# A graph layer on one core: the first 240 chunks packed apart, and layer norm of x moved into group 0

### What is the reference?

```python
h = jnp.maximum(_layernorm(x, axis=-1), 0.0)
msg = jnp.einsum('ed,fd->ef', h[src], W_msg)
agg = jax.ops.segment_sum(msg, dst, num_segments=N)
agg = agg / jnp.maximum(deg, 1.0)[:, None]          # deg: edges of each destination
out = jax.nn.relu(jnp.einsum('nd,fd->nf', h, W_self) + b_self + agg)
return x + _layernorm(out) * gamma + beta
```

### What was edited?

The head of 240 chunks is loaded from the inputs and packed on its own, in buffers that are used later for other things, and stored ahead of the other rows. The integer edges move from the slab into h_f32 and h_lo, so that tiles of layer norm from the sixteenth on wait until all chunks are packed. The one-hots of the steps are compared in half precision, in pairs. The first batch of x is loaded ahead of the sources. Statistics of batch 0 go ahead of the marks, the packing of all chunks behind the statistics of batch 1, its second half into group 0, the split of the bias into group 2. ScalarE normalizes tiles by whole batches, all of them in group 0, with their high parts; the low parts of batches 3 and 4 follow in group 1 after the second and fourth batch of one-hots.

```diff
@@ sync
             sp.dma_start(dst_in, chunk_dst).then_inc(dst_landed, 16)
+            load_x(0)
             for h in range(2):
                 sp.dma_start(src_in[:, i, :], chunk_src[:, i, :]).then_inc(src_landed[h], 16)
-            for b in range(NB):
+            for b in range(1, NB):
...
+            sp.wait_ge(cont_turned, 1)
+            sp.dma_start(cont_rows, cont_t[:, :]).then_inc(cont_stored, 16)
+            sp.wait_ge(cont_stored, 16)
+            sp.dma_start(same_win[:, :], ...).then_inc(same_landed, 16)
             sp.wait_ge(gathered[0], 16)
             sp.wait_ge(gathered[1], 16)
...
             sp.dma_start(rows_packed, packed[:, :, :]).then_inc(chunks_stored, 16)
@@ scalar
+            act.dma_start(head_dst, first_dst).then_inc(head_landed, 16)
+            act.dma_start(head_src, first_src).then_inc(head_landed, 16)
...
                 for j in range(b * BT + j0, b * BT + j0 + n):
+                    if j == EDGES_FROM:
+                        act.wait_ge(packed_tiles, 2)
+                        act.wait_ge(packed_parts, 2)
+                        act.wait_ge(packed_low, 2)
...
+            act.wait_ge(head_landed, 32)
+            act.activation(head_tile, head_src, ACT.Copy, ...).then_inc(head_ints, 1)
+            act.activation(head_low, head_src, ACT.Copy, ...).then_inc(head_ints, 1)
+            act.activation(head_pack[:, :, 0:EC], head_dst, ACT.Copy).then_inc(head_packed, 1)
+            act.wait_ge(head_ints, 2)
+            act.activation(head_h[:, :, 2, :], head_tile, ACT.Copy, ...).then_inc(head_packed, 1)
             act.wait_ge(dst_landed, 16)
             (copies of all destinations)
+            act.wait_ge(head_packed, 2)
+            act.wait_ge(head_parts, 2)
+            act.wait_ge(rows_padded, 2)
+            act.dma_start(head_of, head_pack).then_inc(head_stored, 16)
...
-            act.dma_start(head_packed, packed[0:FCP, :, :]).then_inc(head_stored, 16)
...
             def first_group(u):
-                if u < 5:
-                    tile_ln(1, 2 * u, 2)
+                if u == 1:
+                    tile_ln(1, 0, BT)
+                    first_std(2)
                 if u == 3:
-                    first_std(2)
+                    high_part(1)
+                    first_std(3)
+                    tile_ln(2, 0, BT)
                 if u == 5:
-                    high_part(1)
-                if 5 <= u < 10:
-                    tile_ln(2, 2 * (u - 5), 2)
+                    high_part(2)
+                    first_std(4)
+                    tile_ln(3, 0, BT)
+                if u == 7:
+                    high_part(3)
+                    tile_ln(4, 0, KB[4])
+                if u == 9:
+                    high_part(4)
...
-            def second_group(u):
-                if u == 0:
-                    tile_ln(3, 4, 3)
-                if u == 1:
-                    tile_ln(3, 7, 3)
-                    high_part(3)
-                if 2 <= u < 5:
-                    tile_ln(4, 3 * (u - 2), 3)
-                if u == 5:
-                    high_part(4)
@@ vector
+            v.wait_ge(head_ints, 2)
+            v.scalar_tensor_tensor(out=head_h[:, :, 0, :], ...).then_inc(head_parts, 1)
+            v.scalar_tensor_tensor(out=head_h[:, :, 1, :], ...).then_inc(head_parts, 1)
             v.wait_ge(before_mm, 1)
...
-            pack_parts(0)
-            pack_parts(1)
+            first_stats(0)
             v.wait_ge(marks_mm, 1)
...
             v.tensor_copy(cont_t[:, :], p_degs[0:NG, 0:G]).then_inc(cont_turned, 1)
+            first_shifts(0)
...
-            first_stats(0)
-            first_shifts(0)
             first_stats(1)
-            split_bias()
+            pack_parts(0)
...
             def first_group(b):
                 if b == 0:
                     first_shifts(1)
+                    pack_parts(1)
                     first_stats(2)
                 if b == 1:
+                    first_shifts(2)
                     low_part(0)
+                    first_stats(3)
                 if b == 2:
-                    first_shifts(2)
-                    first_stats(3)
+                    first_shifts(3)
+                    first_stats(4)
                 if b == 3:
+                    first_shifts(4)
                     low_part(1)
-                    first_stats(4)
-                if b == 4:
-                    first_shifts(3)
                 if b == 5:
-                    first_shifts(4)
                     low_part(2)
...
-                    if g == 1 and b in (0, 2):
+                    if g == 1 and b in (1, 3):
                         low_part(3 + b // 2)
+                    if g == 2 and b == 0:
+                        split_bias()
```

More of the change, by code:

```diff
@@ L53, in build_layer @@
     ROW = EC + -(-3 * EC // 2)
-    FIRST = 2 * G + (-2 * G) % CI
-    FCP = FIRST // CI
+    FIRST = 2 * G
+    HP = 2
     BT = 10
@@ L107, in build_layer, with edges_h @@
     oh_g = overlay(0, 0, OH_G)[0:CP].rearrange("p (i h g) -> p i h g", i=CI, h=3)
+    oh_g2 = overlay(0, 0, OH_G)[0:CP].rearrange("p (i h c e) -> p i h c e", i=CI, h=3, e=2)
     ALL = CI * EC * 4
[L110 to L116, removed]
+    assert OH_G <= NT * PCOL * 2 and 3 * ALL <= NT * D * 4 and ALL <= NT * D * 2
+    def edges_h(n):
+        return h_f32[0:CP].rearrange("p t d -> p (t d)").bitcast(I32)[:, n * CI * EC:(n + 1) * CI * EC].rearrange("p (i e) -> p i e", i=CI)
+    dst_in = edges_h(0)
+    src_in = edges_h(1)
+    tile_i = edges_h(2)
+    low_i = h_lo[0:CP].rearrange("p t d -> p (t d)").bitcast(I32)[:, 0:CI * EC].rearrange("p (i e) -> p i e", i=CI)
+    EDGES_FROM = CI * EC // D
     packed = overlay(1, 0, CI * ROW * 4)[0:CP].bitcast(F32).rearrange("p (i w) -> p i w", i=CI)
@@ L120, in build_layer, with head_edges @@
     oh_k = oh_cell[0:CP].rearrange("p r s c -> p (r s c)")[:, 0:CI * G].rearrange("p (i k) -> p i k", i=CI)
-    dst_in = h_f32[0:CP].rearrange("p t d -> p (t d)").bitcast(I32)[:, 0:CI * EC].rearrange("p (i e) -> p i e", i=CI)
+    def head_edges(n):
+        return o_in[0:G].rearrange("p s t d -> p (s t d)").bitcast(I32)[:, n * HP * EC:(n + 1) * HP * EC].rearrange("p (i e) -> p i e", i=HP)
+    head_dst = head_edges(0)
+    head_src = head_edges(1)
+    head_tile = head_edges(2)
+    head_low = head_edges(3)
+    head_row = oh_pairs[0:G].rearrange("p r s c -> p (r s c)")[:, 0:HP * ROW * 2]
+    head_pack = head_row.bitcast(F32).rearrange("p (i w) -> p i w", i=HP)
+    head_end = head_row.bitcast(F16).rearrange("p (i w) -> p i w", i=HP)[:, :, 5 * EC:2 * ROW]
+    head_h = head_row.bitcast(F16).rearrange("p (i w) -> p i w", i=HP)[:, :, 2 * EC:5 * EC].rearrange("p i (c e) -> p i c e", c=3)
     edge_rows = sb("edge_rows", [G, 2, ROW], F32)
@@ L183, in build_layer @@
     start_gf = sb("start_gf", [CP, CI], F32)
-    start_g = sb("start_g", [CP, CI], F32)
-    start_k = sb("start_k", [CP, CI], F32)
+    starts = sb("starts", [CP, 4, CI], F32)
+    start_g = starts[:, 0, :]
+    start_k = starts[:, 1, :]
+    jump_hi = starts[:, 2, :]
+    jump_lo = starts[:, 3, :]
+    starts2 = sb("starts2", [CP, 4, CI, 2], F16)
     jump = sb("jump", [CP, CI], F32)
     jump_f = sb("jump_f", [CP, CI], F32)
-    jump_hi = sb("jump_hi", [CP, CI], F32)
-    jump_lo = sb("jump_lo", [CP, CI], F32)
-    start_k2 = sb("start_k2", [CP, CI, 2], F16)
     iota_k = sb("iota_k", [CP, G], F16)
@@ L218, in build_layer @@
     src_landed = [sem("src_landed0"), sem("src_landed1")]
+    head_landed = sem("head_landed")
+    head_ints = sem("head_ints")
+    head_packed = sem("head_packed")
+    head_parts = sem("head_parts")
     tiles_i = sem("tiles_i")
@@ L300, in build_layer @@
     rows_packed = chunk_rows.rearrange("(p i) w -> p i w", i=CI)
-    head_packed = chunk_head.rearrange("(p i) w -> p i w", i=CI)
+    head_of = chunk_head.rearrange("(p i) w -> p i w", i=HP)
+    first_src = src[0:FIRST * EC].rearrange("(p i e) -> p i e", i=HP, e=EC)
+    first_dst = dst[0:FIRST * EC].rearrange("(p i e) -> p i e", i=HP, e=EC)
     def node_tiles(rows, t0, k):
@@ L331, in _, with load_x @@
             sp.dma_start(dst_in, chunk_dst).then_inc(dst_landed, 16)
+            def load_x(b):
+                for p, t, part in node_tiles(x, b * BT, KB[b]):
+                    sp.dma_start(x_f32[p, b * BT + t.start:b * BT + t.stop, :], part).then_inc(x_landed[b], 16)
+            load_x(0)
             for h in range(2):
@@ L334, in _ @@
                 sp.dma_start(src_in[:, i, :], chunk_src[:, i, :]).then_inc(src_landed[h], 16)
-            for b in range(NB):
+            for b in range(1, NB):
                 if b == NB - 1:
                     sp.wait_ge(padded, 1)
-                for p, t, part in node_tiles(x, b * BT, KB[b]):
-                    sp.dma_start(x_f32[p, b * BT + t.start:b * BT + t.stop, :], part).then_inc(x_landed[b], 16)
+                load_x(b)
             sp.dma_start(bias_in[:, :], b_self.rearrange("(a d) -> a d", a=1).to_broadcast([3, D])).then_inc(bias_landed, 16)
```

(59 more changed lines are left out.)

### What does the profiler show before the change?

One profiled execution on the slowest core, in us unless ns is written; L12 is line 12 of the kernel. 1 busy time (PEld: TensorE's weight loads), 2 busy tenths in 40 slices (PEclk: granted clock), 3 DMA queues, 4 the chain that ended last, 5 costly groups with the idle time before them and its releaser, 6 DMA issues.

```text
span 807.8 us, 21924 instructions
## 1 busy us (share of the span) xinstructions
PE 712.4 (88%) x9331; PEld 651.1 (81%) x9331; DVE 716.0 (89%) x1222; ACT 603.2 (75%) x859; POOL 180.4 (22%) x94
## 2 busy tenths in 40 slices
PE   1233599999999999999999999999999999999991
PEld 1132499999999999999999898888989988989881
DVE  6894599888888888889999999999999999999946
ACT  4477477777777777777788887878878878888741
POOL 1110012333333333332232211222123122120010
PEclk9975699999999999999999999999999999999996
DMA  8580000000000000000010110101010101001002
GB/s 221 145 250 0 8 7 12 12 12 12 15 12 13 13 13 13 13 13 21 13 31 26 34 40 15 39 18 41 14 40 22 40 14 45 27 28 32 21 11 69
DMA packets 30939, 28.82 MB, mean 36 GB/s; under 512 B 2428, under 2 KB 28013, under 8 KB 30601
## 3 DMA queue, kind: packets, MB, share of 16 engines
q1 hardware_dynamic: 26974, 17.91, 7.8%
q0 software_dynamic: 3840, 9.22, 4.0%
q10 hardware_dynamic: 30, 0.30, 0.2%
HBM read 15.50 MB, written 13.56 MB: 36 GB/s over the span
## 4 chain that ended last, share of the span: by engine, by line
PE 50%; DVE 32%; ACT 11%; issue 5%; DMA 1%; SPq 0%; POOLq 0%; DVEq 0%
PE p_main L1021 27%; PE p_cnt L1011 16%; DVE oh_cell L877 10%; ACT slab L586 6%; DVE oh_pairs L874 5%; DVE low_oh L862 5%; DVE high_oh L860 3%; DVE stats L635 2%; PE p_misc L1061 2%; ACT o_in L503 2%; PE p_main L1042 1%; ACT tabs L457 1%; DVE mv L638 1%; DVE sums L840 1%; DMA h_f<-in_dst 1%
## 5 line engine op out<-in xcount | busy, mean ns | idle before, releaser
L586 ACT ACTIVATE slab<-p_cnt 128x980 f16<-128x980 f32 x473 | 464.2, 990 | 162.2 <-PE p_cnt L1011 156.4
L1021 PE MATMUL p_main<-slab,h_hi 128*128 128x240 f16 (+1 forms) x1960 | 424.7, 265 | 0.8 <-ACT rows L513 0.8
L1021 PE MATMUL p_main<-slab,h_lo 128*128 128x240 f16 (+1 forms) x1960 | 424.4, 265 | 0.0
L1011 PE MATMUL p_cnt<-oh_cell,oh_pairs 125*128 125x98 f16 x4730 | 291.5, 210 | 52.6 <-DVE oh_cell L877 51.9
L1011 PEld LDWEIGHTS p_cnt<-oh_cell,oh_pairs 125*128 125x128 fp8e4 x4730 | 256.9, 99 | 68.9 <-DVE oh_cell L877 61.4
L877 DVE TENSOR_TENSOR oh_cell<-iota_cell,tabs 125x1960 f16<-125x1960 f16 (+1 forms) x237 | 276.0, 1164 | 0.0
L1021 PEld LDWEIGHTS p_main<-slab,h_hi 128*128 128x128 f16 x1960 | 191.3, 98 | 9.6 <-issue 1.0
L1021 PEld LDWEIGHTS p_main<-slab,h_lo 128*128 128x128 f16 x1960 | 191.2, 98 | 8.4
L874 DVE TENSOR_TENSOR oh_pairs<-high_oh,low_oh 125x1280 uint16<-125x1280 uint16 (+1 forms) x237 | 191.3, 807 | 0.0
L407 POOL DMA_INDIRECT edge_rows<-chunk_rows,chunk_of x38 | 117.9, 3103 | 289.0 <-ACT tabs L457 242.9
L415 POOL DMA_INDIRECT agg_rows<-rows,row_of x40 | 58.1, 1453 | 306.8 <-ACT rows L513 306.8
(11 more groups left out here) (149 smaller groups left out, 374.0 us busy)
## 6 DMA issues: line engine op xcount, KB each, us to landing
agg_rows<-zero_row SPq DMA_DIRECT2D x1, 3072.0 KB
x_f<-in_x SPq DMA_DIRECT2D x4, 640.0 KB, 11.2
o_in<-agg_rows SPq DMA_DIRECT2D x10, 256.0 KB, 2.9
out<-o_in SPq DMA_DIRECT2D x10, 256.0 KB, 3.2
chunk_rows<-slab SPq DMA_DIRECT2D x1, 1956.2 KB
same_win<-cont_rows SPq DMA_DIRECT2D x1, 1200.0 KB, 6.6
h_f<-in_dst SPq DMA_DIRECT2D x1, 781.2 KB
slab<-in_src SPq DMA_DIRECT2D x2, 390.6 KB
```

The lines of the kernel that those rows point to most:

```text
L586: act.activation(slab[:, par, :, u * PS * WIN:(u + 1) * PS * WIN].rearrange("p t (b c) -> p b t c", b=2), p_cnt[:, u % 2, :, 0:US * MC].re ...
L1011: mm = pe.matmul(o, oh_part[:, r, k, :], oh_cell[:, r, k, :].rearrange("p (t r) -> p t r", r=WIN), start=(s == 0), stop=(s == US - 1), ski ...
L1021: mm = pe.matmul(p_main[:, par, 0:cols], (h_hi, h_lo)[part][:, a, :], slab[:, par, a, 0:cols], start=(m == 0), stop=(m == 2 * NT - 1))
```

### What were the times without the change?

| what | value |
|---|---|
| median of the timed runs | 809.79 us |
| the profiled execution's own time | 809.62 us |
| its span | 807.8 us |
| TensorE busy | 712.4 us, 88% of the span |
| VectorE busy | 716.0 us, 89% |
| ScalarE busy | 603.2 us, 75% |
| 67 to 97 us: TensorE, VectorE, ScalarE busy | 12.21, 12.83 and 16.89 of 30 us, granted clock 0.61 |
| 97 to 116 us: the same | 17.20, 17.84 and 11.88 of 19 us, granted clock 0.85 |
| 116 to 135 us: the same | 19.00, 17.68 and 15.27 of 19 us, granted clock 1.00 |

### Did it help?

New time over old: 0.9746, so faster.

The changed kernel takes 788.85 us (median of 4 runs, 787.91 to 789.33) against 809.29 us for the kernel before in the same comparison: 20.44 us less, a ratio of 0.9746 with a 95% interval of 0.9729 to 0.9763. The profiled execution has a span of 787.5 us where the kernel before had 807.8.

What follows compares the result with a forecast made beforehand. It took TensorE as busy throughout from group 2, so gains come from the opening and groups 0 and 1: 809.8 - 5 (opening) - 17 (group 1) + 4 (group 0) is 791.8, called 791 us, 784 to 798 in 8 of 10 cases.

Steps and rivals of the forecast that it cites:

- time won ahead of the steady groups reaches the end whole: From group 2 on TensorE is busy throughout, so a microsecond won before that point should reach the end whole.
- Group 1: 17 us: Group 1, VectorE: its waits of 7.31 and 9.87 us for high parts both go, 17 us less.
- The low parts' place: Group 1: the waits go with all tiles normalized in group 0 and two low parts after later one-hots; 17 us together.
- The price: 4 us in group 0: Group 0 receives some 8.5 us on ScalarE and 2.2 us of packing on VectorE; ScalarE idles there, so 4 us lost.
- The opening: 5 us: Before group 0: bias split and second half of packing leave, first gather comes earlier; group 0 begins near 27.5 us, 5 less.
- Group 2 gets the bias, mostly in VectorE's slack: Group 2 receives the 2.4 us split of the bias, mostly in idle time of VectorE; no loss in the sum.
- The low clock, with no change: Start of group 1: TensorE begins at the low clock as before; nothing won or lost.
- The stored chunks land late: Group 0: late store and ScalarE tiles waiting for packing swell it by over 24 us, to 813 us; slower given 0.04.

### Why the prediction came out as it did

The main cause of the measured 20.44 us is the end of a ring of waits in groups 0 and 1: VectorE stood before a low part until ScalarE had made the high part, ScalarE came to that high part only behind counts that TensorE had not made, and TensorE got no one-hots for them while VectorE stood. It ended because ScalarE now makes all normalized tiles and high parts of x in group 0. With the layer norm alone moved (ScalarE's tiles and high parts, and VectorE's statistics and shifts that feed them), and opening and low parts left as they were, the kernel took 789.54 us, 19.9 us less than before; with everything else changed and the layer norm left as it was, it took 807.8 us, 1.45 us less.

The forecast was 791 us, within 784 to 798; it named the two waits of VectorE in group 1 as the main term, and that mechanism held. So did its premise that time won ahead of the steady groups reaches the end whole: the lead is 20.1 us at the start of group 3 and 20.3 at the end. Its steps:

**"Group 1: 17 us."** It reckoned that the two waits before low parts, 7.31 and 9.87 us, would vanish. Both did. On VectorE group 1 went from 34.91 to 19.88 us, so the term measured 15.0 us; read at another mark, ScalarE's first slot computation (made once in each group for the next one, behind the first copy of counts), from that of group 1 to that of group 2, it measured 17.65. On VectorE the group is still 3 us longer than the next one was before, and 2.23 us of that are a wait for TensorE. TensorE had waited three times for ScalarE's copies, 8.6 us in all, up to 68.26 us, the first two times in the counts of group 0, and made its first products of group 1 at the low clock.

**The low parts' place.** The forecast put the end of the waits down to ScalarE's normalizing in group 0 and to the low parts' standing behind later one-hots, together. Only the first was needed: moving the layer norm of group 1 into group 0 gave 789.54 us with no wait before the low parts. Moving the low parts alone gave 800.17 us, less than half of the gain, with waits of 5.49 and 3.37 us left. They are two ways to open one ring, and they don't add up: with both, and the opening as before, the kernel took 790.7 us.

**"The price: 4 us in group 0."** This step failed. Group 0 became shorter on VectorE, 32.50 us in place of 34.83, although 2.2 us of packing came into it. VectorE had waited in group 0 too: the last low part of that group stood 3.25 us until its high part was made, a wait that is now gone. The line of the kernel before:

```profile
66.00 1.49 DVE L766 TENSOR_TENSOR h_lo<-h_f,h_hi 128x1280 f16<-128x1280 f32 x1 [3.25 <-ACT h_hi L474]
```

The price was paid on ScalarE, which copied its last counts of group 0 at about 69.3 us, 40.7 us after the group's start, where it took 34.5 before. VectorE had run ahead into the one-hots of group 1 by then, and TensorE still made its first product at 70.16 us, 4.4 us sooner than before. So 6.2 us were added to one engine, and the others did not wait for them in the same measure; what they did wait shows in the 3 us by which group 1 is still longer.

**"The opening: 5 us."** Group 0 began 4.03 us sooner, so the stretch itself was read well enough, but little of it is a gain. With the opening and the bias changed alone, group 0 began 4.8 us sooner, group 2 2.6 us sooner, and the time was 1.45 us better (0.8 to 2.3 by the interval): the moved packing made group 0 2.2 us longer and the moved bias group 2 1.3 us. On top of the moved layer norm and low parts the kernel took 790.7 us without the new opening and 788.85 us with it; the intervals of the two ratios, 0.9747 to 0.978 and 0.9729 to 0.9763, overlap, so the opening's share is not measurable there.

**"Group 2 gets the bias, mostly in VectorE's slack."** This step failed as well. VectorE was busy for 15.56 of the 16.72 us of group 2 before, so only 1.16 us were free there. After, TensorE waits 2.11 us for the one-hots behind the bias, and from ScalarE's first slot computation in group 2 to that in group 3 it takes 19.11 us; it took 16.87 before, and 16.87 again with the bias put back into the opening. So 2.24 us were lost of 2.4 moved. With the bias put back the kernel took 788.84 us, the same time as the changed kernel: the runs show no gain from moving it.

**"The low clock, with no change."** Before, TensorE's matmuls ran at the low level of the two, 1.2 GHz, in group 0, from 72.96 to 89.0 us in group 1, and again from 98.8 to 102.7 us; ahead of these last two stretches it had stood for 8.7 and 6.4 us. After, group 0 has the low level too, but group 1 only to 72.5 us, and from there on into group 2 equal matmuls show 2.4 GHz. So there was a change. Its share is small: with spare matmuls keeping the clock up through group 1 of the kernel before, 2.36 us were gained, and VectorE still waited 6.94 and 7.89 us before the low parts.

**"The stored chunks land late."** This way to the other side, with group 0 over 24 us longer and a time of 813 us, did not come. The store of the chunks began at 36.77 us and the first gather behind it at 52.29; ScalarE's slots for group 2 at 70.16 us did not wait for the gathered rows, and no tile of the layer norm in group 0 waited for the packing.

The sum came within 2.2 us of the measurement because the misses point both ways, and that part is luck. Read on VectorE, the opening brought 1.0 us less than was reckoned, group 1 2.0 less and group 2 1.25 less, while group 0 came out 6.3 us better.

On the order in which an engine works: in the Trainium skill, "TensorE: Matmul & The Clock Gate", section "Architectural detail: the array is 16× 32×32, not 1× 128×128", says that the queues of ScalarE and VectorE are strictly first in, first out. The traces agree: VectorE stood 9.87 us before one low part, while the one-hots behind it, which TensorE was waiting for, were not begun.

### What carries over to other kernels?

When engines that keep their program order stand by turns, each with about half of a stretch busy, look for a ring: follow one wait to the engine that ends it, ask what that engine was waiting for, and go on until the first engine comes round again. The ring of this kernel opened at either of two links, and their gains did not add, so the cheapest link is worth trying alone: one moved line was worth 9 us here, and the earlier layer norm nearly all of the gain. Work that is moved to get it out of the way must be followed to its new place; the room in a stretch is what the busy time leaves of it (1.16 us for VectorE here), and 2.4 us did not fit.

### What did the runs show of the hardware?

The granted clock of a stretch can read full where the matmuls run at half. In the changed kernel it reads 1.00 throughout the first 80 us, and in the kernel before up to 48 us, where ten count matmuls took 1.00 us at 43.22 and 0.61 at 103.55. The columns of the first fence are those of the stretches above; the second is TensorE's timeline after, around 72 us.

```profile
62.00:72.40 10.40, 5.81 (x56) 4.99 (x57) 9.61 (x10) 9.83 (x18) 0.00 (x0) 1.00 0.00 0
```

```profile
71.15 0.40 PE L1052 MATMUL p_main<-slab,h_lo 128*128 128x240 f16 x1
71.35 0.40 PE L1052 MATMUL p_main<-slab,h_hi 128*128 128x240 f16 x1
...
72.72 0.26 PE L1052 MATMUL p_main<-slab,h_hi 128*128 128x240 f16 x1
72.82 0.27 PE L1052 MATMUL p_main<-slab,h_lo 128*128 128x240 f16 x1
```

At 71 us matmuls of 240 columns start 200 ns apart, which is one column per cycle at 1.2 GHz; at 72.7 us they start 100 ns apart, by rounded starts. The clock was low until TensorE had worked with few breaks from 68.26 us on, and the record shows nothing of it. The spacing of equal matmuls is the surer reading, and by it the mean clocks of the whole span, 0.965 before and 0.992 after, are both too high. The Trainium skill, in "TensorE: Matmul & The Clock Gate", section "What's actually happening", says that the throttled state is the default and that activity releases it, with which the spacing agrees.
